# Moving the beta addition of a two-layer graph network from the end of the kernel into its first layer, and dealing out the last rows anew among three engines

**Trace summary.** The page is one execution under the profiler, slowest core; times in us unless marked ns, Lnnn a source line. Parts: engine busy times, 40 slices in busy tenths (PEclk is TensorE's granted clock), DMA queues, the critical chain, the costliest instruction groups (busy, mean ns, idle before and its releaser), DMA issues.

```text
span 715.8 us, 22925 instructions
## 1 busy us (share of the span) xinstructions
PE 618.3 (86%) x9998; PEld 535.4 (75%) x9998; DVE 574.6 (80%) x1043; ACT 517.0 (72%) x479; POOL 122.7 (17%) x150
## 2 busy tenths in 40 slices
PE   0899999999999962999898898997998998999750
PEld 0776666666666642999898898996998987999750
DVE  5884676564664546888999989999989999989988
ACT  1783655555465337999799897998997998997431
POOL 0000010100100110130221212212202302202474
PEclk9999999999999975899999999999999999999985
DMA  7883799998988022673892793866757927938622
GB/s 232 319 298 128 285 383 359 380 349 339 362 308 360 22 76 78 125 151 96 157 205 66 139 208 67 170 154 115 139 136 136 170 83 150 188 89 168 128 87 91
DMA packets 33632, 134.13 MB, mean 187 GB/s; under 512 B 3712, under 2 KB 12800, under 8 KB 24064
## 3 DMA queue, kind: packets, MB, share of 16 engines
q0 software_dynamic: 12672, 46.14, 34.3%
q1 hardware_dynamic: 20000, 86.19, 31.9%
q10 hardware_dynamic: 864, 0.36, 0.2%
HBM read 82.28 MB, written 4.26 MB: 121 GB/s over the span
## 4 chain that ended last, share of the span: by engine, by line
PE 46%; DVE 42%; ACT 5%; issue 4%; DMA 1%; SPq 0%; DVEq 0%; ACTq 0%
PE ps L1340 23%; PE ps L1417 16%; DVE arena_a L1032 9%; DVE arena_a L1023 6%; DVE arena_b L1053 4%; DVE arena_b L1032 4%; PE ps L1298 4%; DVE arena_a L1041 3%; ACT arena_a L684 3%; PE ps L1282 2%; DMA arena_b<-in_x_dram 1%; DVE arena_b L1041 1%; DVE arena_b L1023 1%; DVE arena_b L385 1%; DVE cent_hT L1200 1%
## 5 line engine op out<-in xcount | busy, mean ns | idle before, releaser
L1417 PE MATMUL ps<-arena_b,arena_a 128*128 128x99 bf16 x6144 | 293.7, 209 | 31.1 <-DVE arena_a L1032 25.7
L1417 PEld LDWEIGHTS ps<-arena_b,arena_a 128*128 128x128 fp8e4 x6144 | 282.0, 98 | 37.7 <-issue 17.0
L684 ACT ACTIVATE arena_a<-arena_a,nsj 128x2048 int8<-128x2048 f32 x136 | 263.1, 1994 | 20.3 <-PE ps L1417 19.1
L1340 PE MATMUL ps<-arena_b,adjT 128*128 128x388 bf16 x1024 | 174.4, 327 | 1.5 <-DVE arena_b L834 1.5
L1340 PEld LDWEIGHTS ps<-arena_b,adjT 128*128 128x128 fp8e4 x1024 | 99.0, 97 | 67.8 <-issue 1.8
L1032 DVE TENSOR_TENSOR arena_a<-arena_a,adjT 128x1024 uint32<-128x1024 uint32 x96 | 116.1, 1219 | 15.6 <-ACT arena_a L684 9.8
L570 ACT ACTIVATE adjT<-ps 128x1024 uint16<-128x1024 uint16 x64 | 62.4, 1020 | 84.4 <-PE ps L1298 84.3
L1417 PE MATMUL ps<-arena_b 128*128 128x99 bf16 x2048 | 101.7, 209 | 10.5 <-DVE arena_b L1032 10.2
L536 POOL DMA_DIRECT2D arena_a<-adjT x72 | 64.9, 901 | 261.1 <-PE ps L1417 261.1
L1417 PEld LDWEIGHTS ps<-arena_b 128*128 128x128 fp8e4 x2048 | 95.1, 98 | 11.7 <-issue 5.9
L684 ACT ACTIVATE arena_b<-arena_a,nsj 128x2048 int8<-128x2048 f32 x48 | 93.3, 1995 | 0.2
(11 more groups left out here) (161 smaller groups left out, 464.5 us busy)
## 6 DMA issues: line engine op xcount, KB each, us to landing
arena_a<-in_adj_dram SPq DMA_DIRECT2D x64, 1024.0 KB, 6.9
arena_a<-adjT POOLq DMA_DIRECT2D x72, 512.0 KB, 6.0
arena_a<-si_rows SPq DMA_DIRECT2D x8, 1024.0 KB, 6.9
arena_b<-adjT POOLq DMA_DIRECT2D x16, 512.0 KB, 5.0
arena_b<-in_x_dram SPq DMA_DIRECT2D x4, 512.0 KB, 7.2
arena_b<-in_x_dram SPq DMA_DIRECT2D x16, 128.0 KB, 5.2
x_rows<-arena_b SPq DMA_DIRECT2D x16, 128.0 KB, 2.3
arena_a<-x_rows SPq DMA_DIRECT2D x2, 1024.0 KB, 6.9
```

Of the source, the lines that this page charges most:

```text
L684: last = nc.scalar.activation(unit_i8[slot(u)][:, :, p], srow[g], ACT.Sign, scale=-1.0, bias=nsj[:, h, jj * 4 + 2 * k + p:jj * 4 + 2 * k + ...
L1340: last = nc.tensor.matmul(ps_l0[s % 2][B % 2], adj_f8[:, J // 2, B * P:(B + 1) * P, J % 2], v0[:, J, :], start=(J == 0), stop=(J == NB - 1))
L1417: return nc.tensor.matmul(ps_acc[:, n // 2, at:at + W1], unit_f8[slot(u)][:, n * P:(n + 1) * P, p], v1[:, group].rearrange("q s c -> q (s ...
```

**Old kernel.**

| what | us |
|---|---|
| VectorE busy over the span | 574.6 (80%) |
| TensorE busy over the span | 618.3 (86%) |
| GpSimd busy over the span | 122.7 (17%) |
| TensorE busy in 75 to 270 (first layer) | 186.32 of 195.00 |
| last TensorE stretches of the sweep, 32 matmuls each: start and length | 678.05, 2.85; 680.70, 1.75; 682.29, 1.58 |
| VectorE idle before the last sums (L1053), until TensorE | 2.05 |
| the eight sums L1053, from 687.18 | 3.91 |
| L1076, L1080, L1095, L1101 in the last sweep | 1.65, 1.13, 1.47, 1.64 |
| L1076, L1095, L1101 in the sweep before it (chain; timeline for the two last) | 0.62, 0.68, 0.68 |
| GpSimd's gamma product L549 / residual sum L552, each of 512 columns, first of each | 1.26 / 1.60 |
| GpSimd's column sum L517, 128 columns | 0.46 |
| ScalarE's normalisation L734: 16 blocks from 682.07 | 6.27 |
| VectorE's gamma product L1256 / residual sum L1259 of one group | 0.68 / 0.69 |
| `scales(1)` done, and the last VectorE instruction done | 705.4, 713.27 |
| x1 block stored from SyncE, median to landing | 2.3 |
| x block loaded from SyncE, median to landing | 5.2 |
| in the first layer: L933 (centred rows) on VectorE starts | 151.36 |

**Task.**

```python
# x: (4096, 128) f32; adj: (4096, 4096) int32
h = relu(layernorm(x))
x = x + L0(h, adj)           # one-head attention, masked softmax over all columns
h = relu(layernorm(x))
x = x + L1(h, adj)           # four heads of 32 columns

def L1(x, adj, W, a, gamma, beta):
    ...
    out = einsum('nhm,mhd->nhd', attn, h).reshape(N, 128)
    mu, var = out.mean(-1), out.var(-1)
    return gamma * (out - mu) * rsqrt(var + 1e-5) + beta
```

**Patch.** Beta is added to x1 by GpSimd in the first layer, and the last rows are dealt out anew.

- GpSimd now has the whole traffic of `xb` in the first layer: it waits for the centred rows, adds beta to x1, stores it to DRAM, waits for the store, and loads x for the block after the next. SyncE's `body` keeps only the adjacency loads. beta is loaded at the start, by ScalarE's queue.
- The eight beta additions of GpSimd at the end are gone.
- First half: VectorE multiplies by gamma and adds the residual for groups 0 and 1, ahead of the last sums; GpSimd does groups 2 and 3, once the first of the last eight sums is read.
- Second half: VectorE does group 4 alone in two operations per block; groups 5, 6 and 7 are normalised by ScalarE and finished by VectorE. GpSimd has none of them (it had group 7).
- ScalarE takes the first half's square root ahead of the sweep's last compare.

```diff
-        VECTOR_GROUPS, POOL_GROUPS, SHARED_GROUPS = (NOG // 2, NOG // 2 + 1), (NOG - 1,), (NOG - 2,)
+        FIRST_GROUPS, POOL_GROUPS, VECTOR_GROUPS, SHARED_GROUPS = (0, 1), (2, 3), (4,), (5, 6, 7)
...
-                    if q == 1 and has3:
-                        sp.wait_ge(x1_made, t - 2)
-                        sp.dma_start(x1_dram[:, t - 3], flat(xb[:, v])).then_inc(x1_stored[v], 16)
...
+            def keep_rows(s):
+
+                v = s % 2
+                pool.wait_ge(cent_made, NT + s + 1)
+                nc.gpsimd.tensor_tensor(xb[:, v], xb[:, v], bet[:, :].unsqueeze(1).to_broadcast([P, 2, D]), ALU.add)\
+                    .then_inc(x1_beta, 1)
+                pool.wait_ge(x1_beta, s + 1)
+                pool.dma_start(x1_dram[:, s], flat(xb[:, v])).then_inc(x1_stored[v], 16)
+                if s + 2 < NT:
+                    pool.wait_ge(x1_stored[v], 16 * (s // 2 + 1))
+                    pool.dma_start(flat(xb[:, v]), x_v[:, s + 2]).then_inc(xb_in[v], 16)
...
-            pool.wait_ge(gb_in, 32)
-            for n in range(NOG):
-                if n % (NOG // 2) == 0:
-                    pool.wait_ge(o_x1[n // (NOG // 2)], 16)
-                nc.gpsimd.tensor_tensor(o_x1_rows(n), o_x1_rows(n),
-                                        bet[:, :].unsqueeze(1).to_broadcast([P, OG, D]), ALU.add)\
-                    .then_inc(o_xbeta, 1)
-            pool.wait_ge(o_xbeta, NOG)
-            for k, n in enumerate((*range(NOG // 2), *POOL_GROUPS)):
-                pool.wait_ge(o_norm, k + 1)
+            pool.wait_ge(gb_in, 16)
+            pool.wait_ge(o_x1[0], 16)
+            pool.wait_ge(bank_read, 2 * HEADS * BANKS + 1)
+            for k, n in enumerate(POOL_GROUPS):
+                pool.wait_ge(o_norm, n + 1)
...
+                        if (h, g, jj) == (HEADS - 1, 1, PAIRS - 1):
+                            deviation(0)
...
+            scales(0)
             flip_far(H, 1, NU - 2)
             flip_far(H, 1, NU - 1)
+            dve.wait_ge(gb_in, 16)
+            dve.wait_ge(o_x1[0], 16)
+            for k, n in enumerate(FIRST_GROUPS):
+                dve.wait_ge(o_norm, n + 1)
+                scaled_rows(n)
+                finished_rows(n, k + 1)
             sums(H, 1)
...
-            for n in SHARED_GROUPS:
-                dve.wait_ge(o_norm, NOG // 2 + 1 + SHARED_GROUPS.index(n) + len(POOL_GROUPS))
+            for k, n in enumerate(SHARED_GROUPS):
+                dve.wait_ge(o_norm, NOG // 2 + k + 1)
+                made += 1
+                scaled_rows(n)
+                finished_rows(n, made)
```

More of the change, by code:

```diff
@@ L280, in gnn_two_layers @@
         o_x1 = [sem(f"o_x1_{k}") for k in range(2)]
-        o_xbeta = sem("o_xbeta")
+        beta_in = sem("beta_in")
+        x1_beta = sem("x1_beta")
         o_norm = sem("o_norm")
@@ L418, in masks_read, with body @@
                     sp.wait_ge(masked, t * len(DVE_Q) + at + 1 - len(DVE_Q))
-            def body(t, u, has0, has1, has3, half):
-                v = 1 - u
+            def body(t):
                 for q in range(4):
[L424 to L428, removed]
-                    if q == 1 and has3:
-                        sp.wait_ge(x1_made, t - 2)
-                        sp.dma_start(x1_dram[:, t - 3], flat(xb[:, v])).then_inc(x1_stored[v], 16)
[L432 to L437, removed]
+                    if not isinstance(t, int) or t > 0:
+                        masks_read(t, q)
+                    sp.dma_start(stage[q], adj_v[t, q // 2][:, (q % 2) * HALF:(q % 2 + 1) * HALF])\
+                      .then_inc(adj_in[q], 16)
             sp.wait_ge(w_in, 16 * 6)
[L440 to L443, removed]
+            body(0)
+            for t in range(1, 4):
+                body(t)
             with sp.Fori(2, NT // 2) as half:
-                body(half * 2, 0, True, True, True, half)
-                body(half * 2 + 1, 1, True, True, True, half)
-            body(NT, 0, False, True, True, NT // 2)
+                body(half * 2)
+                body(half * 2 + 1)
             si_v = si_dram.rearrange("(g h b) m -> h g (b m)", h=HEADS, g=2)
@@ L463, in _ @@
             first_rows(0)
-            body(NT + 1, 1, False, False, True, NT // 2)
-            body(NT + 2, 0, False, False, True, NT // 2 + 1)
             first_rows(1)
@@ L475, in _ @@
             sp.wait_ge(v1_made, HEADS * NCH)
-            for to, vector in ((gam, gamma), (bet, beta)):
-                sp.dma_start(to, vector.partition_broadcast(P)).then_inc(gb_in, 16)
+            sp.dma_start(gam, gamma.partition_broadcast(P)).then_inc(gb_in, 16)
             for u in range(2):
@@ L488, in store @@
                              o_x1_rows(n).rearrange("m (t p) d -> m t (p d)", p=2)).then_inc(o_out, 16)
-            for n in range(NOG // 2):
-                sp.wait_ge(o_made, n + 1)
+            for n in FIRST_GROUPS:
+                sp.wait_ge(o_made_dve, n + 1)
                 store(n)
[L493 to L496, removed]
+            for k, n in enumerate(POOL_GROUPS):
+                sp.wait_ge(o_made, k + 1)
                 store(n)
-            for k, n in enumerate((*VECTOR_GROUPS[1:], *SHARED_GROUPS)):
-                sp.wait_ge(o_made_dve, k + 2)
+            for k, n in enumerate(VECTOR_GROUPS + SHARED_GROUPS):
+                sp.wait_ge(o_made_dve, len(FIRST_GROUPS) + k + 1)
                 store(n)
@@ L513, in _ @@
                                         base=0, pattern=[[-1, P]], channel_multiplier=1).then_inc(consts, 1)
[L515 to L519, removed]
             nc.gpsimd.memset(colsum[:, :], 0.0).then_inc(colsum_steps, 1)
             pool.wait_ge(colsum_steps, 1)
[L525 to L531, removed]
+            def keep_rows(s):
[8 more added lines that the diff above has]
+                    pool.dma_start(flat(xb[:, v]), x_v[:, s + 2]).then_inc(xb_in[v], 16)
+            pool.wait_ge(beta_in, 16)
+            for s in range(2):
+                pool.dma_start(flat(xb[:, s]), x_v[:, s]).then_inc(xb_in[s], 16)
+            for s in range(NT):
+                keep_rows(s)
+                pool.wait_ge(h1_made, 2 * s + 2)
+                for B in (2 * s, 2 * s + 1):
+                    nc.gpsimd.tensor_tensor(colsum[:, :], colsum[:, :], row(hx, B, slice(0, D)), ALU.add)\
+                        .then_inc(colsum_steps, 1)
+                    pool.wait_ge(colsum_steps, B + 2)
             for u in added:
@@ L561, in _ @@
             act.dma_start(batt[:, :], b_att.partition_broadcast(P)).then_inc(w_in, 16)
+            act.dma_start(bet, beta.partition_broadcast(P)).then_inc(beta_in, 16)
             act.wait_ge(consts, 5)
@@ L672, in _, with deviation @@
                 body(t, t % 2, False, True, False)
+            def deviation(g):
+                blk = slice(g * GB, (g + 1) * GB)
+                act.wait_ge(o_aggr, 7 * (g + 1))
+                nc.scalar.activation(std[:, blk], mv[:, blk, 1], ACT.Sqrt, bias=eps[:, :]).then_inc(o_std, 1)
             def compare_unit(h, g, jj, k):
@@ L724, in _, with normalise @@
                             v1_high(act, *V1_STARTS[at - 2])
[L727 to L730, removed]
+            def normalise(g, groups):
                 act.wait_ge(o_bias_made, g + 1)
-                for n in (POOL_GROUPS + SHARED_GROUPS if g else range(NOG // 2)):
+                for n in groups:
                     for B in range(n * OG, (n + 1) * OG):
@@ L736, in _ @@
                     last.then_inc(o_norm, 1)
+            normalise(0, FIRST_GROUPS + POOL_GROUPS)
+            deviation(1)
+            normalise(1, SHARED_GROUPS)
         @block.vector
@@ L1105, in first_chunk @@
             def first_chunk():
+                dve.wait_ge(x1_beta, NT)
                 dve.wait_ge(exps_made, 2)
@@ L1221, in _, with scaled_rows, finished_rows @@
                             statistics(0)
-                        if (h, g, jj) == (H, 1, 7):
-                            scales(0)
+            def scaled_rows(n):
+                nc.vector.tensor_tensor(o_rows(n), o_rows(n), gam[:, :].unsqueeze(1).to_broadcast([P, OG, D]),
+                                        ALU.mult).then_inc(o_gam_dve, 1)
+            def finished_rows(n, k):
+                dve.wait_ge(o_gam_dve, k)
+                nc.vector.tensor_tensor(o_x1_rows(n), o_rows(n), o_x1_rows(n), ALU.add).then_inc(o_made_dve, 1)
+            scales(0)
             flip_far(H, 1, NU - 2)
             flip_far(H, 1, NU - 1)
+            dve.wait_ge(gb_in, 16)
[4 more added lines that the diff above has]
+                finished_rows(n, k + 1)
             sums(H, 1)
@@ L1237, in _ @@
             scales(1)
-            dve.wait_ge(gb_in, 32)
-            dve.wait_ge(o_xbeta, NOG)
+            dve.wait_ge(o_x1[1], 16)
+            made = len(FIRST_GROUPS)
             for n in VECTOR_GROUPS:
@@ L1245, in _ @@
                                                           op0=ALU.subtract, op1=ALU.mult)
+                made += 1
```

(2 more changed lines are left out.)

**Outcome.** Run time went down by 1.2%.

The changed kernel took 709.21 us (median of 4 runs, 709.05 to 709.43) beside 718.29 us for the kernel before (4 runs, 715.59 to 720.25). The recorded ratio of the executions is 0.9882, 95% interval 0.9862 to 0.9901; the quotient of the two medians is 0.9874. The span of the profiled execution fell from 715.8 to 707.4 us.

The account below looks back on a forecast made before the run. The end was taken as bound by VectorE, TensorE's last sweep, then VectorE again, with GpSimd slowing VectorE on SBUF. Savings of 3.5 + 3.7 + 1.5 = 8.7 us gave 708.5 us, range 704.5 to 713.5.

Parts of the forecast that it names:

- The stretched AND and TensorE's wait: Last sweep: without GpSimd's beta additions TensorE saves a 3.05 us wait and the slow restart behind it, about 4.2 us.
- GpSimd slows VectorE wherever both work on SBUF: End of the kernel: general claim that GpSimd slows VectorE there; clearest case an AND of 6.49 us against 1.23.
- Groups 0 and 1 on VectorE ahead of the sums: Ahead of the last sums: four VectorE operations, 2.75 us, where it had waited 2.05; some 0.7 us given back, net 3.5.
- The divisions: Behind the sums: 4.7 us of stretching beside GpSimd's gamma work, one stretched operation stays, 3.7 us saved.
- The tail: After the second half's scales: VectorE needs 6.4 us instead of 8.0, 1.5 us saved.
- The first layer: An xb buffer has 19.6 us for addition, store, load and two issues, about 10; nothing changes much.
- The strongest way to the other side: First layer: GpSimd's stores and loads land late or slow VectorE, 1 us per block on 16 blocks, giving 725 us.

**Why the prediction was right in its range, and which terms were off.**

The forecast was 708.5 us, range 704.5 to 713.5, faster; measured were 709.21 us, ratio 0.9882. The main cause: GpSimd's eight beta additions stood at the end, where VectorE sets the pace. VectorE's AND stood still while the first four ran (6.49 us instead of 1.22), and TensorE waited 3.05 us for it; the second four kept GpSimd's gamma products back (the first began at 690.04 us, against 678.32 with the additions moved away), so that more of these ran beside VectorE's divisions and stretched them. Moving the beta addition into the first layer, with the last rows dealt out as before, already gave a ratio of 0.9923: 4.53 us less up to the end of the last sums, and 2.24 less in the divisions. Dealing the rows out anew with the additions left at the end gave 1.0004. The rest, to 0.9882, comes from the new dealing, and only once the additions are away.

- **The stretched AND and TensorE's wait: right in kind, a little small.** The forecast took 3.05 us of wait and a slow restart (32 matmuls in 2.85 us instead of 1.58), 4.2 us; the two add to 4.3. After the change the AND takes 1.22 us instead of 6.49, TensorE doesn't wait, and its sweep ends 4.57 us earlier, counted from the start of the first half's statistics (22.66 for 27.23). That GpSimd's additions are the cause was shown by putting four of them back, on rows nobody needed then: the AND went to 5.59 us, TensorE waited 2.15, and the kernel took 712.32 us. The Trainium skill (SBUF — State Buffer, Who interferes with whom) says that a VectorE instruction with two SBUF inputs contends with a GpSimd instruction that reads SBUF, and one fully blocks. By that rule one of the two waits, and the traces agree: the AND did. Its record starts 0.15 us ahead of the first addition (671.50 and 671.65), and yet it was held through all four.
- **"GpSimd slows VectorE wherever both work on SBUF": too wide.** The AND, the compare and the products with two inputs were slowed. The second half's statistics (16 operations, one input from SBUF) took 3.19 us beside GpSimd's products in the kernel before, and the first half's 3.18 without any; the sums weren't slowed either. No term of the forecast hung on that.
- **Groups 0 and 1 on VectorE ahead of the sums: too dear.** The forecast took back 0.7 us of their 2.75. In the kernel with only the beta addition moved, where VectorE has no such rows, the sums ended 0.47 us earlier (24.23 for 24.70 us after the start of the statistics). So the end of the sums moved by 4.06 us and not by the 3.5 of the forecast.
- **The divisions: the term was mis-sized.** The forecast left one stretched product behind the sums and saved 3.7 us; measured are 3.15 (9.29 to 6.14). GpSimd's four operations, begun with the first sum, reached over two products (1.26 for about 0.7, and 1.76), not one.
- **The tail: right.** 1.5 us were forecast, 1.66 measured (7.95 to 6.29). With the last rows dealt out as before (GpSimd on the last group), and only the beta addition moved, the tail took 7.96 us.
- **The first layer: right in outcome, with a wait left out.** GpSimd's addition took 0.73 us (0.75 estimated), but it began 6.0 us after the centred rows, as GpSimd first waits for its column sum; the forecast's 10 us for addition, store and load became 17 (149.2 to 166.2). The load still landed some 5.5 us before its use. The addition stretched one small VectorE product per block (0.25 to 0.61 us), and TensorE was busy 25.00 us in each stretch of 25 from 75 to 225 us all the same, so neither this nor the earlier adjacency loads moved the end. The strongest way to the other side, 1 us lost per block, didn't come.
- **What the sum hid.** That 8.7 us were forecast and 8.87 measured from the start of the statistics is in part luck: 0.56 us too little ahead of the divisions and 0.55 too much in them cancel. And the forecast added the terms as if each part of the change earned its own. They depend on each other: with the additions left at the end, the dealing still saved 4.9 us in divisions and tail, but lost 4.8 ahead of them, since VectorE's rows of the first half then ran beside GpSimd's second four additions at 1.64 to 1.77 us instead of 0.69.

**What to carry to other kernels.**

- GpSimd was busy for only 17% of the span, and its work at the end still wasn't free. Before handing elementwise SBUF work to GpSimd, look at what VectorE does beside it: here 5.24 us of additions held an AND of VectorE for 5.27. Put such work where VectorE doesn't set the pace, as in the first layer here.
- In the timeline, look for single instructions of a group that are much longer than its mean (6.49 us where others take 1.22), and for what runs on the other engine at that time; the group's mean hides them.
- Test the parts of a combined change one by one: the parts here were worth 0.9923 and 1.0004 alone, and 0.9882 together.

**What the runs showed of the hardware that was not expected.**

Four GpSimd operations without a wait between them held VectorE off as one block: its AND took 6.49 us, the 5.24 of the four and its own time. With a wait after each, VectorE came in between: 2.85 us, while GpSimd's four took 8.24. So here the waits between GpSimd's operations decided how long VectorE stood still at a stretch; spacing them alone gave a ratio of 0.9970.

The compare with one SBUF input was stretched as well, to 2.30 us from 1.28, when the spaced additions ran beside it; the sums, which read PSUM, were not (0.56 to 0.57 us each in all eight sweeps of the kernel before, though GpSimd worked beside the last ones). The Trainium skill (SBUF — State Buffer, Who interferes with whom) names tensor-scalar operations among those that can use both port pairs, and says that a reduction never contends on trn2; the traces agree with both.

TensorE's restart was slow after one wait and not after another. The view of busy time by stretch, first of the kernel before, then of the kernel with the four additions put back (stretch, its length, busy us and instructions of PE, PEld, DVE, ACT and POOL, granted clock, DMA share, GB/s):

```profile
669.00:675.00 6.00, 5.89 (x128) 5.74 (x128) 5.89 (x4) 1.86 (x3) 3.91 (x4) 1.00 0.89 171
678.00:681.00 3.00, 2.95 (x36) 2.96 (x37) 2.90 (x3) 0.00 (x0) 0.00 (x0) 0.50 0.27 52
681.00:690.00 9.00, 8.56 (x191) 8.41 (x189) 6.18 (x11) 6.27 (x16) 5.08 (x4) 1.00 0.27 104
```

```profile
677.00:680.00 3.00, 2.97 (x66) 2.97 (x67) 2.89 (x3) 0.00 (x0) 0.00 (x0) 1.00 0.24 57
```

After 3.05 us of idling the granted clock was 0.50, 1.2 GHz, and 32 matmuls took 2.85 us; after 2.15 us it was 1.00, 2.4 GHz, and they took 1.61. With the rows dealt out anew and the additions left at the end, TensorE idled 3.06 us and the 32 matmuls took 2.73. So the stall of the kernel before cost 1.2 us beyond the wait itself, in the first 32 matmuls alone.
